# Expert weights loaded through ScalarE's DMA queue, and a new order of GpSimd's work inside a unit

**Profile.** The page is one execution under the profiler, slowest core; times in us unless marked ns, Lnnn a source line. Parts: engine busy times, 40 slices in busy tenths (PEclk is TensorE's granted clock), DMA queues, the critical chain, the costliest instruction groups (busy, mean ns, idle before and its releaser), DMA issues.

```text
span 943.3 us, 14763 instructions
## 1 busy us (share of the span) xinstructions
PE 889.7 (94%) x3748; PEld 684.2 (73%) x3748; DVE 732.8 (78%) x1018; ACT 593.0 (63%) x940; POOL 392.6 (42%) x326
## 2 busy tenths in 40 slices
PE   4989899799999999999999999999999999999996
PEld 3767676567777777777777777777777777777774
DVE  6699987667877787778778877887788778878774
ACT  3667665576656666666666666666566666666663
POOL 4576675243434343444344433443344334432321
PEclk9999999999999999999999999999999999999998
DMA  6300011432233223322322232223222322222224
GB/s 214 107 23 23 23 40 29 159 85 68 71 109 93 68 70 111 93 69 73 106 92 69 73 110 88 74 70 110 86 71 71 109 90 74 70 67 69 73 91 150
DMA packets 39791, 78.77 MB, mean 84 GB/s; under 512 B 4640, under 2 KB 6048, under 8 KB 39776
## 3 DMA queue, kind: packets, MB, share of 16 engines
q1 hardware_dynamic: 39200, 78.43, 26.8%
q10 hardware_dynamic: 576, 0.17, 0.1%
HBM read 70.06 MB, written 8.52 MB: 83 GB/s over the span
## 4 chain that ended last, share of the span: by engine, by line
PE 29%; DVE 25%; issue 18%; ACT 12%; POOL 6%; DMA 5%; SPq 2%; DVEq 2%; POOLq 0%; ACTq 0%
PE ps L367 29%; ACT arena_r L583 7%; DVE arena_r L961 4%; DVE arena_f L991 3%; DVE arena_f L988 3%; DVE arena_f L1010 2%; DVE arena_f L1019 2%; DMA arena_r<-packed_scratch 2%; DVE arena_r L963 2%; DVE arena_f L955 2%; DMA scales<-in_scale 2%; POOL arena_r L1096 1%; ACT arena_f L583 1%; POOL arena_f L1137 1%; DVE y L969 1%
## 5 line engine op out<-in xcount | busy, mean ns | idle before, releaser
L583 ACT ACTIVATE arena_r<-arena_f 64x512 fp32r<-64x512 f32 (+4 forms) x490 | 311.2, 638 | 184.5 <-DVE arena_f L1010 97.7
L367 PE MATMUL ps<-h_split,arena_r 128*128 (+3 forms) x1056 | 275.9, 401 | 4.2 <-DVE h_split L827 2.4
L1137 POOL TENSOR_TENSOR arena_f<-arena_f 128x512 f32<-128x512 f32 x64 | 82.8, 1293 | 396.8 <-ACT arena_f L728 396.8
L367 PE MATMUL ps<-arena_r 128*128 128x512 f32 (+3 forms) x880 | 230.0, 399 | 9.7 <-DVE arena_r L810 5.2
L367 PEld LDWEIGHTS ps<-h_split,arena_r 128*128 128x128 f32 (+1 forms) x1056 | 196.4, 188 | 57.1 <-issue 7.4
L367 PE MATMUL ps<-h_split,W_even 128*128 (+3 forms) x768 | 202.6, 399 | 1.4 <-POOL W_even L1074 1.1
L367 PEld LDWEIGHTS ps<-arena_r 128*128 128x128 f32 (+3 forms) x880 | 163.4, 188 | 53.1 <-ACT arena_r L583 5.5
L367 PEld LDWEIGHTS ps<-h_split,W_even 128*128 128x128 f32 (+1 forms) x768 | 142.4, 186 | 40.5 <-issue 4.7
L367 PE MATMUL ps<-arena_r,W_even 128*128 128x512 f32 (+4 forms) x640 | 165.6, 395 | 3.2 <-DMA arena_r<-packed_scratch 3.2
L367 PEld LDWEIGHTS ps<-arena_r,W_even 128*128 128x128 f32 (+4 forms) x640 | 118.9, 186 | 34.3 <-issue 3.6
L1141 POOL TENSOR_TENSOR arena_f<-arena_f 128x512 f32<-128x512 f32 x64 | 112.9, 1763 | 41.7 <-ACT arena_f L758 41.7
(11 more groups left out here) (99 smaller groups left out, 847.7 us busy)
## 6 DMA issues: line engine op xcount, KB each, us to landing
arena_f<-soft_scratch SPq DMA_DIRECT2D x128, 256.0 KB, 3.4
arena_r<-packed_scratch SPq DMA_DIRECT2D x192, 48.0 KB
arena_f<-soft_scratch SPq DMA_DIRECT2D x64, 128.0 KB
raw<-in_raw SPq DMA_DIRECT2D x8, 996.0 KB, 5.5
y<-in_xT SPq DMA_DIRECT2D x8, 512.0 KB, 4.1
out_T<-y SPq DMA_DIRECT2D x8, 512.0 KB, 3.7
packed_scratch<-arena_r SPq DMA_DIRECT2D x24, 128.0 KB
scales<-in_scale SPq DMA_DIRECT2D x8, 368.0 KB, 4.5
```

Source lines behind the costliest of these rows:

```text
L367: mm = pe.matmul(out, lhsT, rhs, start=first and n == 0, stop=last and n == len(parts) - 1)
L583: return act.activation(out, in_, ACT.Copy)
L1137: pool.tensor_tensor(sC, sC, scl[cur.p], ALU.mult).then_inc(scC[cur.p], 1)
```

**Starting point.**

| what | before |
|---|---|
| time, median of 3 runs | 947.73 us (947.36 to 948.15) |
| time of the profiled execution | 945.14 us |
| its span | 943.3 us |
| TensorE matmul (PE) busy | 889.7 us, 94% |
| VectorE (DVE) busy | 732.8 us, 78% |
| ScalarE (ACT) busy | 593.0 us, 63% |
| GpSimd (POOL) busy | 392.6 us, 42% |
| mean granted TensorE clock | 0.992 |

**Task.**

```python
h = relu(((n * v + v.sum(1)) * relu(q @ W3 + b3)[:, None]) @ W2 + b2)
scores = softmax(h @ gate_weight.T); topk_w, topk_idx = top_k(scores, 6)
flat = w_dense[:, inv_mapping]              # tokens x 8 groups x 8
scalar = flat.sum(-1); soft = softmax(where(flat == 0, -1e9, flat))

def fused_linear(x, W, qa, qb, scale, w):
    mix = sum over k of w[:, k] * (x @ qa[k].T @ qb[k].T)
    return x @ W.T + scale * mix

def expert(...):                            # eight times, on all tokens
    xe = h + w @ muW.T
    gate = silu(fused_linear(xe, gate weights)); up = fused_linear(xe, up weights)
    return fused_linear(gate * up, down weights)
y = einsum('fth,tf->th', experts' outputs, scalar)
out = x + y + (silu(h @ sh_gate_W.T) * (h @ sh_up_W.T)) @ sh_down_W.T
```

**Modification.** Three things are done. The two SyncE issues of an expert's raw weights in steps 7 and 8 are taken out, and one function of ScalarE, called at the end of its step 7 (15), issues all three transfers; it covers the loads of experts 2 to 7, while those of experts 0 and 1 stay with SyncE. In a step of GpSimd, the piece comes ahead of the two scale products instead of behind them. The same holds for `adapter_weights` in step 7 (15). `fold` stays behind the scale products of step 8 (16).

```diff
@@ sync: steps
-                if t in (7, 15):
-                    with sp.If(more):
-                        next_split(cur.e + 2)
-                if t in (8, 16):
-                    with sp.If(more):
-                        next_rest(cur.e + 1)
@@ scalar
+            def next_expert(e):
+
+                act.wait_ge(piece_hi, e * PIECES)
+                act.wait_ge(piece_lo, e * PIECES)
+                act.wait_ge(g_mm, e)
+                act.wait_ge(adw_hi, e)
+                act.wait_ge(adw_lo, e)
+                e = real(e)
+                act.dma_start(raw[:, 0:SPLITW], raw_d[bass.ds(e * P, P), 0:SPLITW]).then_inc(raw_in, 16)
+                act.dma_start(raw[:, ADR:RAWW], raw_d[bass.ds(e * P, P), ADR:RAWW]).then_inc(raw_in, 16)
+                row = scale_d[bass.ds(e, 1), :]
+                act.dma_start(scb[:, :], bass.AP(row.tensor, row.offset, [[0, P], [1, QW + H]])).then_inc(raw_in, 16)
...
+                if t in (7, 15):
+                    with act.If(more):
+                        next_expert(cur.e + 2)
                 if t in (8, 16):
                     with act.If(more):
                         g_high(cur.e + 1)
@@ gpsimd
             for prev, cur, nxt, (t, j), more in steps(pool):
+                if j is not None:
+                    with when(pool, t, (9, 10), more):
+                        piece(cur.e + 1, 1 - cur.w, j * 2 + (t - 1) % NCH, cur.e * (NCH // 2))
+                if t == 7:
+                    adapter_weights(cur.e + 1, 1)
+                if t == 15:
+                    with pool.If(more):
+                        adapter_weights(cur.e + 1, 0)
                 with when(pool, t, (16,), more):
...
                 if t in (8, 16):
                     with pool.If(more):
                         fold(cur.e + 1)
-                if j is not None:
-                    with when(pool, t, (9, 10), more):
-                        piece(cur.e + 1, 1 - cur.w, j * 2 + (t - 1) % NCH, cur.e * (NCH // 2))
-                if t == 7:
-                    adapter_weights(cur.e + 1, 1)
-                if t == 15:
-                    with pool.If(more):
-                        adapter_weights(cur.e + 1, 0)
```

More of the change, by code:

```diff
@@ L251, in load_split @@
             def load_split(e):
-                e = real(e)
                 sp.dma_start(raw[:, 0:SPLITW], raw_d[bass.ds(e * P, P), 0:SPLITW]).then_inc(raw_in, 16)
             def load_rest(e):
-                e = real(e)
                 sp.dma_start(raw[:, ADR:RAWW], raw_d[bass.ds(e * P, P), ADR:RAWW]).then_inc(raw_in, 16)
```

**After the run.** The edit saved 1.1% of the run time.

| what | before | after |
|---|---|---|
| median | 947.94 us (947.36 to 950.34, 4 runs) | 938.17 us (937.09 to 939.07, 4 runs) |
| time of the profiled execution | 945.14 us | 939.07 us |
| its span | 943.3 us | 937.3 us |
| VectorE's first add into `y` in the unit loop | 208.99 us | 211.02 us |

The ratio is 0.9892 (95% interval 0.9872 to 0.9912): the kernel is 9.8 us faster.

A forecast was written before the change was run, and what follows sets the result against it. The prediction took TensorE to bound the unit loop, its matmuls busy for 94% of the span, so only its idle time could be won. 947.7 - 5.1 + 0.6 = 943.2 us, range 939.5 to 947.0.

The forecast's parts named there:

- last split piece late: At changes of expert, TensorE waits for GpSimd's last piece; issued one unit earlier, this wait goes: 7 x 0.37 = 2.6 us.
- scales late: At changes of expert, g_products waits for the scales; issued a third of a unit or more earlier, they save 1.3 us.
- 48 KB load late: Packed load queued behind the 996 KB one holds TensorE 2.3 us, little of it real: 0.2 us per change, 1.2 us.
- ScalarE's issue work: Three DMA issues in ScalarE's 1.21 us gap make its next chain 0.3 to 0.5 us late: 0.1 us six times, 0.6 lost.
- the base: The time of the kernel before from which the forecast subtracted its terms: 947.7 us.
- The named way to a slower kernel: Issue holds ScalarE 2.5 us; TensorE waits about 1.3 us more at six changes, 7.8 us, for 950.4; slower had chance 0.09.

**Why the prediction was too small.**

The kernel became 9.8 us faster (947.94 to 938.17 us, ratio 0.9892, interval 0.9872 to 0.9912). The forecast was 943.2 us, a gain of 4.5, with 939.5 as its lower bound. Direction and place were right; four terms of the sum were not, and the largest miss is in the first two, what a late split piece and late scales cost.

| term | forecast | measured |
|---|---|---|
| last split piece late, seven changes of expert | 2.6 | 4.0 |
| scales late, six changes | 1.3 | 2.6 |
| 48 KB load late, six changes | 1.2 | 0.5 |
| ScalarE's issue work | -0.6 | 0 |

The two kernels' steps at the changes of expert differ by 7.4 us and their whole unit loops by 8.0 (the four terms add to 7.1, as the last three are read from another pair of events than the first). Taken off the forecast's 947.73 us, the 8.0 make 939.7, just inside its range. The other 1.8 of the 9.8 us are no term of the forecast's, and what made them stays open (see the base, below).

**Main cause of the outcome.** TensorE stood at each change of expert for operands that came late, and three of these waits went. Measured from one of VectorE's adds into `y` to the next, the step in which the last split piece of the next expert's weights is due fell from 12.98-13.03 to 12.41-12.44 us at seven changes (4.0 us), and the two steps behind it, in which a 48 KB load and the scales are awaited, from 148.18 to 144.75 us over six changes (3.4 us). From the first such add to the end the profile of before took 734.3 us and that of after 726.3 us. Each half did its own share alone: with only GpSimd's order changed the kernel took 944.67 us and the first step fell to 12.43; with only the loads moved to ScalarE it took 943.55 us and the other two fell to 24.1 us together, while the first stayed at 13.0. Both beside 948.22 us.

**The piece that comes too late: mis-sized, 2.6 us forecast, 4.0 measured.** The forecast took 0.37 us a time from the list of waits. The step shrank by 0.57 us. The list counts a wait from the recorded end of the matmul before, but where nothing is awaited the next matmul starts 0.16 us ahead of that end. The same two groups of matmuls, in the kernel before and, without a wait, after:

```profile
448.79 3.43 PE L367 MATMUL ps<-arena_r,W_even 128*128 128x512 f32 x14
452.61 1.23 PEld L367 LDWEIGHTS ps<-h_split,arena_r 128*128 128x128 f32 x6 [0.83 <-issue]
452.61 1.66 PE L367 MATMUL ps<-h_split,arena_r 128*128 128x512 f32 x6 [0.40 <-POOL arena_r L1074]
```

```profile
448.37 3.42 PE L359 MATMUL ps<-arena_r,W_even 128*128 128x512 f32 x14
451.40 1.35 PEld L359 LDWEIGHTS ps<-h_split,arena_r 128*128 128x128 f32 x6
451.63 1.56 PE L359 MATMUL ps<-h_split,arena_r 128*128 128x512 f32 x6
```

From start to start it is 452.61 - 448.79 = 3.82 us with the recorded wait of 0.40 and 451.63 - 448.37 = 3.26 without: 0.56 us, and the recorded waits of 0.37 to 0.40 us come to 0.53 to 0.56 in this way. In addition load and matmul start together at 452.61 before and the six matmuls take 1.66 us, while after, the loads run 0.23 us ahead and they take 1.56. This fits the Trainium skill, TensorE: Matmul & The Clock Gate, Step-by-step: what each phase is for: weight loads are pulled ahead of running matmuls. Measured from one down-adapter product of TensorE to the next, which takes in both, the step shrank by 0.6 us.

**The scales: mis-sized too, 1.3 us forecast, 2.6 measured.** From the down-adapter product of step 8 to the small product that needs the scales (`g_products`) the kernel before took 9.99, 9.83, 10.10, 9.64, 10.63 and 9.62 us, after 9.61 to 9.65; and from there to the next down-adapter product 3.30 to 3.41 against 3.28. Together that is 2.6 us. The forecast's list began at 290 us and so left out a wait of 0.30 us at 288.8. The rest is again the way in which the list counts: 0.16 us are missing at each of the four late changes, and waits under 0.15 us are not listed at all. The second change (9.83) stands in no list of TensorE's matmul waits, yet its weight load waited for the scales:

```profile
382.65 0.30 PEld L367 LDWEIGHTS ps<-raw 128*128 128x128 f32 x2 [0.47 <-DMA scales<-in_scale]
382.66 1.93 PE L367 MATMUL ps<-raw 128*128 128x496 f32 x4
```

In the kernel after, the four products take 1.83 us instead of 1.93.

**The packed load behind the 996 KB: 1.2 us forecast, 0.5 measured in that one trace, and no forecast for others.** The forecast said that little of the 2.3 us is real, since the next product also waits for the low part of the product before. In the profile of before the step from one down-adapter product to the next lost 0.5 us over the six changes. The hidden part is real too: with the load out of the way TensorE stands up to 1.0 us for that low part at every change, 5.0 us in five, from 290 to 830 us. But where the packed load lands varies. With the 996 KB left on SyncE's queue, GpSimd's order new and only the rest and the scales moved to ScalarE, the two steps still summed to 149.33 us, 4.6 above the whole change (1.8 of it by a fall of the clock behind a wait), the packed load held TensorE for up to 2.1 us, and the kernel took 943.67 us. What a wait costs is the part that sticks out over the next wait. An average slack of about 1 us does not hide a landing that varies by more than that.

**ScalarE's issue work: forecast 0.6 us, measured nothing.** Of the three issues of 0.34 to 0.36 us the first two, at 464.67 and 465.19, went out while ScalarE's copies ran (464.20 to 465.49), and the third (465.69 to 466.03) in the idle time behind them. The next copy came at 466.61 after 1.13 us of idle, as in the steps without issues. The forecast had put all three into that gap as if the engine's sequencer and its arithmetic took turns. The named way to a slower kernel, an issue that holds ScalarE for 2.5 us, did not occur.

**The base.** The terms were read in a profiled execution of 945.14 us and taken off a median of 947.73. The first phase, which the change doesn't touch, took 208.99 us there, the shortest of all eight profiles taken (the others 209.59 to 212.86). A second profiled execution of the kernel before took 950.14 us: its first phase was 3.9 us longer, at a granted clock of 0.93 against 0.98, and its steps at the changes of expert 1.2 us longer. One fall of the clock behind a wait of 1.79 us makes up 1.8 us of these steps, so without it they were no longer than in the first profile. How much of the 9.8 us is such falls (in the three profiles with all loads on ScalarE's queue none occurred from 200 to 835 us), and how much the first phase on the day, these profiles do not tell: the unit loops differ by 8.0 us, or 9.2 with the second profile of before (735.4 us).

**What made the loads harmless.** For the scales it was the earlier issue, which gave 2.6 us. It does so from SyncE's queue as well: with all three loads issued there in step 7 no wait for the scales was left either. But that kernel took 960.97 us, since the packed load was issued 1.1 us later and held TensorE for up to 4.57 us. For the packed load two things helped. In the kernel after, the 996 KB go out 6.1 to 6.3 us behind it and it lands 2.9 to 3.7 us after its issue, against 5.0 to 6.4 before. And SyncE issues it about 0.7 us sooner. The second is enough: with the 996 KB issued on ScalarE's queue 1.29 us ahead of the packed load, that load was usable 6.32 us after its issue, as with one queue (6.30), and the kernel still took 938.55 us, because the landing fell inside the wait for the low part. The Trainium skill, DMA: Bandwidth & Descriptors, Issuing engines are not separate DMA queues, says that DMAs of different engines interleave on the same 16 DMA engines and that a second issuer saves only issue time; the trace agrees, with 6.32 against 6.30 us and the 0.7 us. An issue of the large load from ScalarE's queue at exactly SyncE's moment was not tried.

**What to carry to other kernels.**

Read what a wait costs from the distance between two like events, one step with it and one without, not from the list of waits: here a recorded 0.37 us cost 0.57. Where loads from memory end a wait, take more than one profiled execution, and take the terms off the execution in which they were read. Keep a large load off the queue whose next small load is urgent; here that alone was enough. Issued behind the small load, it also let the small one land 2 to 3 us sooner.

**What the runs showed of the hardware.**

- After TensorE had stood for 4.57 us, its granted clock was 0.50 (1.2 GHz, the lower level) from 573 to 577 us and 0.85 over the next 8 us. After waits of 1.79 and 1.88 us it was 0.72 and 0.71 in a stretch of 4 us, and the step behind took 1.8 us longer both times; after a wait of 2.10 us it stayed at 1.00. In the kernel after, with waits of at most 1.0 us at the changes of expert, it was 1.00 from 200 to 835 us. The Trainium skill, TensorE: Matmul & The Clock Gate, What's actually happening, ties the lower clock to how busy the engine was; the runs agree in direction.
- A 48 KB load landed 3.1 us (median) after its issue in the steps without a large load, and 5.0 to 6.8 us after it when a load of 996 KB had been issued 0.5 to 1.4 us before it, on the same queue or on another.
- A GpSimd instruction can double when it meets VectorE. The subtraction in the split of the adapter weights took 0.46 us behind the scale products and 0.96 us ahead of them, where it runs beside VectorE's L1021 of the kernel after; the work is the same. The Trainium skill, SBUF — State Buffer, Who interferes with whom, has a VectorE instruction with two SBUF inputs contend with a GpSimd instruction that reads SBUF; L1021 has two, and the trace agrees. Since GpSimd idles for over 5 us there, it cost nothing. The first row is of the kernel before, the others are of the kernel after (with a range, duration in ns: least, median, most; then first and last start):

```profile
L1080 POOL TENSOR_TENSOR down_adapter<-raw,down_adapter x6: 460/461/462, 369.1 to 839.3; 128x128 fp32r<-128x128 f32 x6
```

```profile
L1088 POOL TENSOR_TENSOR down_adapter<-raw,down_adapter x6: 950/958/967, 357.5 to 821.9; 128x128 fp32r<-128x128 f32 x6
450.34 0.69 DVE L1021 TENSOR_TENSOR arena_r<-arena_f,arena_r 48x512 fp32r<-48x512 f32 x1 [0.69 <-ACT arena_r L575]
450.39 0.96 POOL L1088 TENSOR_TENSOR down_adapter<-raw,down_adapter 128x128 fp32r<-128x128 f32 x1
```
